# Attention maxima turned to rows by two whole-array products, shifts made by four one-row products

## The edit

The maxima of two batches are written into a mostly zero array `neg_wide`, in columns 0, 32, 64 and 96 of each query tile. Two products with the identity (`turn_maxima`) turn it, so that four partitions of a `score_t` bank hold the maxima as rows of 256 queries; ScalarE copies them to `max_rows` (`maxima_out`). Four products with a contraction of one row each, on rows 0, 32, 64 and 96 of TensorE, then shift both batches (`shift`), each over 512 columns into its own bank. The maxima are turned one visit ahead, after the projections, where `shift_whole` stood; the shifts of both batches stand before the projections.

```diff
+            pool.wait_ge(ones_made, 1)
+            pool.memset(neg_wide[:].bitcast(F32), 0.0).then_inc(ones_made, 1)
...
-            def shift(n, b, rows_of_first):
...
-                for s in range(seq_tiles):
+            def turn_maxima(n, c, to_bank):
+
+                pe.wait_ge(maxed, step_n(n, 2 * c + 2))
+                to = score_t_bank[to_bank]
                 for s in range(seq_tiles):
+                    m = nc.tensor.matmul(to[:, s * P:(s + 1) * P],
+                                         neg_wide[:, s, :], ident_r[:], start=True, stop=True, skip_group_check=True)
+                m.then_inc(rows_turned, 1)
+
+            def shift(n, c):
+
+                for r in range(2):
                     for hh in range(2):
...
-                        m = nc.tensor.matmul(to[:, :, s, at], neg_max[at, b, j:j + 1].broadcast_to([half_q, P]),
-                                             ident_r[at, None, at].broadcast_to([half_q, seq_tiles, half_q]),
...
-            def shift_whole(n, b):
...
+                        row = 32 * (2 * r + hh)
+                        to = score_t_of(2 * c + r, hh).rearrange("p (k q) -> p k q", q=seq)
+                        m = nc.tensor.matmul(to, ones_r[row:row + 1, :],
+                                             max_rows[row:row + 1, None, :].broadcast_to([1, seq_tiles, seq]),
+                                             start=False, stop=True, skip_group_check=True)
+                m.then_inc(shifted, 2)
...
             def score_visit(n, c, after, values=None):
 
-                late = values is not None and c == 1
-                if after is not None and not late:
+                opening, late = values is not None and c == 0, values is not None and c == 1
+                closing = after is None
+                if not (closing or opening or late):
                     score_rows(*after)
-                if values is None or c == 1:
+                if not opening:
                     pe.wait_ge(exped, step_n(n, 2 * c))
                 if values is None:
                     pe.wait_ge(inverted, visit_n(n, c) - 1)
+                if not (opening or closing):
+                    pe.wait_ge(rows_out, visit_n(n, c) + 1)
                 pe.wait_ge(qk_lo_out, proj_n(n, 2 * c + 2))
-                for r in range(2):
-                    if values is not None and c == 0:
-                        for hh in range(2):
-                            pe.wait_ge(*v_out_by(values, v_chunks - 4 + 2 * r + hh))
-                    score_keys(n, 2 * c + r)
-                    if r == 0:
-                        shift(n, 2 * c, 0)
-                        if late:
-                            score_rows(*after)
+                if opening:
+                    for j in (v_chunks - 4, v_chunks - 3):
+                        pe.wait_ge(*v_out_by(values, j))
+                score_keys(n, 2 * c)
+                if opening:
+                    for j in (v_chunks - 2, v_chunks - 1):
+                        pe.wait_ge(*v_out_by(values, j))
+                    turn_maxima(n, c, 2)
+                if opening or late:
+                    score_rows(*after)
+                if opening or closing:
+                    pe.wait_ge(rows_out, visit_n(n, c) + 1)
+                score_keys(n, 2 * c + 1)
+                if late:
+                    shift(n, c)
                 if after is not None:
                     score_rows(after[0], after[1] + 1)
-                shift(n, 2 * c, 1)
+                if not late:
+                    shift(n, c)
...
                 project_visit(kind, n, c, values is not None)
-                shift_whole(n, 2 * c + 1)
+                pe.wait_ge(exped, step_n(n, 2 * c) + 1)
+                turn_maxima(*((n, 1) if c == 0 else (n + 1, 0)), 1)
...
                 score_visit(last, 0, (last, 2))
-                shift_whole(last, 1)
                 weigh_visit(last - 1, 1, "scores")
+                pe.wait_ge(exped, step_n(last, 2))
+                turn_maxima(last, 1, 3)
                 score_visit(last, 1, None)
-                shift_whole(last, 3)
...
+            def maxima_out(n, c, from_bank):
+                act.wait_ge(rows_turned, visit_n(n, c) + 1)
+                nc.scalar.activation(max_rows[:], score_t_bank[from_bank][:, 0:seq], ACT.Copy).then_inc(rows_out, 1)
...
                 if projects:
                     qk_high(n + 1, 2 * c)
                     qk_high(n + 1, 2 * c + 1)
+                    maxima_out(*((n, 1) if c == 0 else (n + 1, 0)), 1)
                 exponentials(n, b + 1, first)
+                if not projects and c == 0:
+                    maxima_out(n, 1, 3)
...
-                nc.vector.tensor_reduce(neg_max[:, b, :], score[:].rearrange("p (u k) -> p u k", k=seq),
+                at = slice(64 * (b % 2), 64 * (b % 2) + 64)
+                to = neg_wide[:, :, at].rearrange("p s (h a) -> p h s a", a=32)[:, :, :, 0]
+                nc.vector.tensor_reduce(to, score[:].rearrange("p (h s k) -> p h s k", h=2, k=seq),
                                         AX.X, ALU.max, negate=True).then_inc(maxed, 1)
```

More of the change, by code:

```diff
@@ L101, in transformer_kernel @@
         ones = sb("ones", [P, 32])
-        neg_max = sb("neg_max", [P, batches, 2 * seq_tiles], F32R)
+        ones_r = sb("ones_r", [P, P], F32R)
+        neg_wide = sb("neg_wide", [P, seq_tiles, P], F32R)
+        max_rows = sb("max_rows", [P, seq], F32R)
         probs_t = sb("probs_t", [P, batches, 2, seq_tiles, seq])
@@ L147, in transformer_kernel @@
         shifted, exped, key_summed = sem("shifted"), sem("exped"), sem("key_summed")
-        keys_scored = sem("keys_scored")
+        rows_turned, rows_out = sem("rows_turned"), sem("rows_out")
+        ones_made = sem("ones_made")
         sum_made, pv_made, inverted = sem("sum_made"), sem("pv_made"), sem("inverted")
@@ L351, in _ @@
                                pattern=[[-1, P]], channel_multiplier=1).then_inc(ident_ready, 1)
-            pool.memset(ones[:], 1.0)
+            pool.memset(ones[:], 1.0).then_inc(ones_made, 1)
+            pool.wait_ge(ones_made, 1)
+            pool.memset(neg_wide[:].bitcast(F32), 0.0).then_inc(ones_made, 1)
+            pool.tensor_copy(ones_r[:].rearrange("p (a b) -> p a b", b=32),
+                             ones[:, None, :].broadcast_to([P, 4, 32])).then_inc(ones_made, 1)
             pool.wait_ge(ident_ready, 1)
@@ L560, in score_keys @@
                 return m
-            def shift(n, b, rows_of_first):
[L564 to L568, removed]
-                for s in range(seq_tiles):
-                    for hh in range(2):
[L571 to L574, removed]
-                        m = nc.tensor.matmul(to[:, :, s, at], neg_max[at, b, j:j + 1].broadcast_to([half_q, P]),
-                                             ident_r[at, None, at].broadcast_to([half_q, seq_tiles, half_q]),
-                                             start=False, stop=(rows_of_first == 1 and s == seq_tiles - 1),
-                                             skip_group_check=True)
-                m.then_inc((keys_scored, shifted)[rows_of_first], 1)
@@ L581, in shift_whole @@
-            def shift_whole(n, b):
-                pe.wait_ge(maxed, step_n(n, b) + 1)
-                for hh in range(2):
-                    to = score_t_of(b, hh).rearrange("p (k q) -> p k q", q=seq)
-                    for s in range(seq_tiles):
[L587 to L592, removed]
+            def turn_maxima(n, c, to_bank):
+                pe.wait_ge(maxed, step_n(n, 2 * c + 2))
+                to = score_t_bank[to_bank]
+                for s in range(seq_tiles):
+                    m = nc.tensor.matmul(to[:, s * P:(s + 1) * P],
+                                         neg_wide[:, s, :], ident_r[:], start=True, stop=True, skip_group_check=True)
+                m.then_inc(rows_turned, 1)
@@ L815, in _ @@
             pe.wait_ge(ident_ready, 2)
+            pe.wait_ge(ones_made, 3)
             for credit in (v_made, qk_made, wo_used, w_down_used, pv_made):
@@ L914, in attention @@
                 n = pair_n(L, kind, 0)
+                maxima_out(n, 0, 2)
                 visit(n, 0, 0, True, True, False)
@@ L1174, in _ @@
             norm_first()
+            dve.wait_ge(ones_made, 3)
             dve.wait_ge(cols_loaded, 16)
```

## What the kernel has to compute

```python
def _attention(x, cond, wq, wk, wv, wo, bo):      # 16 heads of 64
    q = (x @ wq).reshape(B, Sq, N_HEADS, D_HEAD)
    k = (cond @ wk).reshape(B, Sk, N_HEADS, D_HEAD)
    v = (cond @ wv).reshape(B, Sk, N_HEADS, D_HEAD)
    attn = jnp.einsum('bqhd,bkhd->bhqk', q, k) * D_HEAD ** (-0.5)
    attn = jax.nn.softmax(attn, axis=-1)
    out = jnp.einsum('bhqk,bkhd->bqhd', attn, v).reshape(B, Sq, N_HEADS * D_HEAD)
    return out @ wo + bo
h = _layernorm(x, g1, b1)
x = _attention(h, h, wq1, wk1, wv1, wo1, bo1) + x
h = _layernorm(x, g2, b2)
x = _attention(h, cond, wq2, wk2, wv2, wo2, bo2) + x
h = _layernorm(x, g3, b3)
a, gate = jnp.split(h @ w_ff1 + b_ff1, 2, axis=-1)
x = a * jax.nn.gelu(gate, approximate=False) @ w_ff2 + b_ff2 + x
```

## The kernel as it stood

| | |
|---|---|
| median of 3 runs | 656.65 us (654.13 to 659.89) |
| profiled execution | 660.65 us, span 658.7 us |
| granted TensorE clock, whole span | 0.986 |
| busy over the span | PE 94%, DVE 66%, POOL 50%, ACT 45% |
| one steady visit, 257.57 to 264.57 us | 7.00 us: PE 7.00, DVE 5.34, ACT 3.62, POOL 4.14 us busy |
| chain of work that ended last | PE 80%, SP's queue 7%, DVE 4%, ACT 2% |
| `weigh` (L612), 1024 products | 128.2 us busy |
| half shifts (L575), 512 products | 43.1 us busy |
| whole shifts (L588), 256 products | 41.0 us busy |
| maxima (L1054), 128 reductions | 156.0 us busy, 1218 ns each |

### Its profile

One profiled execution on the slowest core, in us unless ns is written; L12 is line 12 of the kernel. 1 busy time (PEld: TensorE's weight loads), 2 busy tenths in 40 slices (PEclk: granted clock), 3 DMA queues, 4 the chain that ended last, 5 costly groups with the idle time before them and its releaser, 6 DMA issues.

```text
span 658.7 us, 17059 instructions
## 1 busy us (share of the span) xinstructions
PE 616.6 (94%) x6237; PEld 493.7 (75%) x6237; DVE 435.8 (66%) x654; ACT 294.0 (45%) x417; POOL 331.8 (50%) x401
## 2 busy tenths in 40 slices
PE   4989999998989999997989999999798999999897
PEld 3777777777777787776767777877686787777787
DVE  6567777733867777733757777777267777777273
ACT  2645455430645445431445455454135455454132
POOL 4236656763256656763121556666522756666320
PEclk9999999998999999998979999999999999999999
DMA  5003433330003422340001133323301132222201
GB/s 176 16 26 90 121 103 87 106 103 24 16 23 89 125 78 71 100 121 22 1 3 33 35 104 101 116 80 97 102 7 33 34 104 72 82 72 73 72 6 33
DMA packets 70873, 45.43 MB, mean 69 GB/s; under 512 B 11120, under 2 KB 67440, under 8 KB 70832
## 3 DMA queue, kind: packets, MB, share of 16 engines
q1 hardware_dynamic: 69568, 44.08, 23.6%
q0 software_dynamic: 80, 0.39, 0.2%
q10 hardware_dynamic: 1184, 0.41, 0.2%
HBM read 10.76 MB, written 0.52 MB: 17 GB/s over the span
## 4 chain that ended last, share of the span: by engine, by line
PE 80%; SPq 7%; issue 5%; DVE 4%; ACT 2%; POOL 1%; DMA 1%; POOLq 0%; DVEq 0%; ACTq 0%
PE pv L612 16%; PE score_t L557 13%; PE score L542 6%; PE pv L473 6%; PE score_t L473 6%; SPq L296 6%; PE score L673 5%; PE score_t L600 5%; PE proj L473 4%; PE score_t L588 4%; PE score_t L575 3%; PE score_t L478 3%; PE pv L478 2%; PE proj L478 2%; PE score L473 1%
## 5 line engine op out<-in xcount | busy, mean ns | idle before, releaser
L410 POOL TENSOR_TENSOR key_sum<-probs_t 128x512 f32<-128x512 f32 x128 | 164.1, 1284 | 157.3 <-ACT probs_t L866 156.6
L1054 DVE TENSOR_REDUCE neg_max<-score 128x4 fp32r<-128x1024 f32 x128 | 156.0, 1218 | 46.4 <-PE score L542 46.3
L866 ACT ACTIVATE probs_t<-score_t 128x1024 f32<-128x1024 f32 x128 | 130.0, 1022 | 120.5 <-PE score_t L575 120.5
L1062 DVE RECIPROCAL inv_rows<-score_t 128x256 f32<-128x256 f32 x64 | 112.5, 1757 | 61.6 <-PE score_t L600 61.6
L612 PE MATMUL pv<-probs_t,v_pair 128*64 128x256 f32 x1024 | 128.2, 394 | 0.2 <-DMA v_pair<-v_sb 0.2
L872 ACT ACTIVATE heads_t<-pv 128x512 f32 (+1 forms) x64 | 38.3, 598 | 152.2 <-PE pv L612 152.2
L420 POOL TENSOR_TENSOR heads_t<-heads_t,inv_wide 128x512 f32 (+1 forms) x64 | 82.2, 1284 | 43.5 <-issue 25.7
L612 PEld LDWEIGHTS pv<-probs_t,v_pair 128*64 128x64 f32 x1024 | 69.4, 140 | 42.2 <-issue 14.4
L557 PE MATMUL score_t<-q_hi,k_lo 64*128 64x256 f32 x512 | 76.6, 293 | 4.7 <-ACT probs_t L866 4.5
L673 PE MATMUL score<-wo_sb,heads_t 128*128 128x128 f32 x512 | 63.4, 282 | 11.3 <-POOL heads_t L420 11.3
L557 PE MATMUL score_t<-q_lo,k_hi 64*128 64x256 f32 x512 | 73.0, 279 | 0.0
(11 more groups left out here) (106 smaller groups left out, 948.7 us busy)
## 6 DMA issues: line engine op xcount, KB each, us to landing
v_pair<-v_sb SPq DMA_DIRECT2D x64, 256.0 KB, 2.7
inv_wide<-inv_rows SPq DMA_DIRECT2D x512, 32.0 KB, 1.8
wq_raw<-in_wq_dram SPq DMA_DIRECT2D x8, 256.0 KB, 3.2
wo_sb<-in_wo_dram SPq DMA_DIRECT2D x8, 256.0 KB, 2.9
wv_raw<-in_wv_self_dram SPq DMA_DIRECT2D x4, 256.0 KB, 4.7
wk_raw<-in_wk_self_dram SPq DMA_DIRECT2D x4, 256.0 KB, 5.0
w_up_raw<-in_w_up_dram SPq DMA_DIRECT2D x4, 256.0 KB, 3.0
wv_raw<-in_wv_cross_dram SPq DMA_DIRECT2D x4, 192.0 KB, 2.6
```

The lines of the kernel that those rows point to most:

```text
L410: pool.tensor_tensor(key_sum[:, b], p[:, :, 0, :], p[:, :, 1, :], ALU.add).then_inc(key_summed, 1)
L866: nc.scalar.activation(probs_t[:, b].rearrange("p h k q -> p (h k q)"), score_t[:, (b % 2) * 1024:(b % 2 + 1) * 1024], ACT.Exp).then_inc(e ...
L1054: nc.vector.tensor_reduce(neg_max[:, b, :], score[:].rearrange("p (u k) -> p u k", k=seq), AX.X, ALU.max, negate=True).then_inc(maxed, 1)
L1062: nc.vector.reciprocal(inv_rows[:, c, :], score_t_bank[0][:, 0:2 * P]).then_inc(inverted, 1)
```

## A guess before measuring

TensorE looked saturated at 7.00 us a visit, with a second chain almost as long hiding nearly all of 38 us less TensorE work; -0.1 to +0.1 us a visit, -2 us in all, gave 654 us, range 641 to 667.

## Timing with the edit

Change in run time: +2.0%.

The changed kernel takes 671.83 us (667.54 to 672.34, 4 runs), the kernel before 658.27 us (654.13 to 661.14, 4 runs): ratio 1.0197, interval 1.0123 to 1.027. It is slower by 13.6 us between the medians; whether by more than 2% the interval leaves open. Slow runs, more than 1.5% above the fastest of their kernel, are left out of medians and ratios; there is one in what follows, of 679.79 us. The profiled execution took 671.79 us, with a span of 669.5 us against 658.7.

A forecast was written before the change was run, and what follows sets the result against it.

The forecast's parts named there:

- a second chain: In steady attention visits, maxima through second score rows, shift, exponential and K's low part to the weighing: almost as long as TensorE's 7.00 us.
- 0.6 us less TensorE work in a visit: Half and whole shifts removed, turning and one-row products added: counted as pure TensorE work, 38 us over 64 visits.
- the result of the shift lands perhaps 0.1 us later: The one-row products take about 0.25 us of TensorE's time, but their last result lands perhaps 0.1 us later than before.
- a visit changes by -0.1 to +0.1 us: Net forecast per attention visit, with nearly none of the 0.6 us of TensorE work expected as gain.
- the weighing could move to 255.55 us at best: Weighing, at 255.69 us before, held by K's low part ready at 255.50; 255.75 if the exponential starts later.
- the one-row products overlap on four tiles: Four one-row products of 512 columns run together on four row tiles, about 0.25 us of TensorE's time.
- the extra copy on ScalarE has room: The added ScalarE copy, about 0.4 us, fits behind the Q copy.
- small gain in closing visits, small loss in opening ones: Closing visits gain a little; opening ones lose a little waiting for the turned rows; -2 us in all.
- The bad case: One-row products don't overlap, take 0.9 us ahead of the exponential; visits grow some 0.6 us, near 690 us; slower overall 0.24.

## Review

### Why the prediction was wrong

The main cause: the first exponential of a visit starts 0.25 us later behind the second score rows, on a chain that had next to no room. The four one-row products work on four 32-row tiles, the score products ahead of them on 64-row tiles, and TensorE took 0.20 to 0.22 us more where that shape changes. The second score rows plus the shift now take 0.87 us (256.55 to 257.42 us), where score rows and half shift had taken 0.62 us (252.44 to 253.06). TensorE's own work did fall, from 7.00 to 6.72 us a visit, but all of that and more went into two waits, 0.18 us for the maxima and 0.25 or 0.16 us for K's low part. A steady visit went from 7.00 to 7.16 and 7.07 us in turn.

In the longer kind of visit it adds up like this. The second score rows start 0.05 us earlier in the visit than before, the exponential 0.26 us later behind them, and the weighing 0.06 us less behind the exponential: 0.15 us later in all (5.27 us into the visit against 5.12). In the other kind of visit it is 0.04 us earlier, 0.25 later, 0.14 less: 0.07 us.

- Forecast: a second chain (maxima, second score rows, shift, exponential, K's copy and low part, weighing) runs almost as long as TensorE's own work, so most of any saving there is lost. Right. With three of four products taken out of the first half shift and of the whole shift of the kernel before, 0.47 us less TensorE work a visit, the visit fell by only 0.17 us and the total by 11 us.
- Forecast: 1.1 us of products removed, 0.45 us added, 0.6 us less TensorE work in a visit. Mis-sized: it fell by 0.28 us. The first half shift and the whole shifts gave back 0.23 + 0.56 us, as counted. The turning costs 0.27 us, not 0.2. And where about 0.05 us was to be saved by putting the one-row products in place of the second half shift, 0.25 us was lost: 0.20 us by the change of shape ahead of them, 0.05 us by their longer stretch to the projections.
- Forecast: the result of the shift lands perhaps 0.1 us later, so a visit changes by -0.1 to +0.1 us. This is the step that failed, by size and not by path: the exponential began 1.09 and 0.99 us after the second score rows in the two kinds of visit, against 0.83 and 0.74, so 0.25 us later. The change of shape is no term in it. With the four shift products made in the 64-row shape of the score rows, they followed these after 0.22 us instead of 0.44; but with two of them on each tile they took 0.69 us instead of 0.43, and the visit stayed at 7.18 and 7.09 us.
- That a late exponential costs the changed kernel time is shown by a run of the changed kernel with the first exponential cut to half its work: its visits fell to 7.02 to 7.06 us, while the same cut left those of the kernel before at 7.00 to 7.01.
- Forecast: the weighing could move to 255.55 us at best. This takes it to start 0.05 us after K's low part; in every trace here where it waits for that, it starts 0.13 to 0.14 us after. So the slack was about 0.08 us smaller.
- Forecast: the one-row products overlap on four tiles. Right: four products of 512 columns took 0.51 us together.
- Forecast: the extra copy on ScalarE has room. Right for TensorE's next steps in a steady visit: it took 0.38 us behind the Q copy, and neither wait above is for it or for the exponential behind it.
- Forecast: small gain in closing visits, small loss in opening ones. The last three weighings of the four attentions took 2.2 us less, 99.5 us against 101.7, but this stretch varies by more than that among kernels with the same order of work (98.7 and 101.2 us in two variants of the changed kernel, 105.8 us in one of the kernel before), so no gain is shown. To the first weighing 1.8 us were lost; in two variants of the kernel before that stretch was itself 1.0 to 1.2 us longer. The loss has a cause in the trace: the first score rows of an attention now stand behind the first key products and the turning (34.05 us, before 32.19), and the projections of that visit began 2.1 us later.
- Forecast: 654 us, with 667 us as the upper end; that was passed by 5 us. The steady visits give 5.4 us of the 10.8 us between the profiled spans, and the stretches between attentions 5.8 us, for which the forecast had no term. At the same clock over the span (0.990) the two kernels' spans are 665.2 and 657.7 us, 7.5 us apart. The rest of the 13.6 us goes with a lower granted clock in the changed kernel's runs (0.975 to 0.990; the kernel before had 0.984 to 0.995 in the runs with a clock on record). In the profiled execution two stretches at mostly half speed lie between attentions, which took 149.2 us in it, while the kernel with one more pair of turning products, profiled at a clock of 0.999, took 141.8 us there. Whether the change itself brings the clock down isn't settled.
- The bad case, shifts that don't overlap, was put near 690 us; 0.6 us in 64 visits on top of the 656.65 us known then is 695 us. It didn't come.

What fell with the experiments is the idea that only the order is to blame. With the shift moved ahead of the second score rows the visit took 7.12 and 7.24 us. The exponential came earlier, but one more change of shape brought TensorE's own work to about 6.97 us, and it still waited for K's low part.

### What to carry to other kernels

Count a change of tile shape as an item of its own: small products that are cheap by their columns cost a stop wherever a neighbour uses another shape (here 0.2 us ahead of them; the stop behind them was there before). Read an engine's own work from the starts of its instructions and take the waits out by hand; a view that books the whole of a wait on the engine hides what is left to gain. Where a saving of one engine's work is to be cashed, find first how far the next chain lies behind (here 0.17 us a visit), by taking the work out altogether. And when new work is put on the path to a result that others wait for, compare when that result lands, not how long the engine is busy.

### What the runs showed of the hardware

- A change from 64-row to 32-row products cost 0.22 us: 0.44 us between the loads of four score products and the next group, against 0.22 us where the next group had the same shape (0.24 us in the kernel before). Back from the one-row products to 64-row ones it was 0.44 us from load to load.
- From 32-row products of 512 columns to whole-array products it was 0.43 us, about twice what the 512 columns of one whole-array product take in the projections (0.23 us). From 64-row to whole-array products it was 0.38 us behind a half shift, against 0.23 us for the same four products ahead of products of their own shape.
- Four one-row products on four row tiles, each writing its own bank, overlapped: 0.51 us for all of them, 504 ns on average for one. With two on each of two tiles they took 0.69 us to the next group instead of 0.43.
- The steady visits of the changed kernel came in pairs of 7.05 to 7.08 and 7.15 to 7.16 us, 47 of the 48 of them (one took 7.47 us). Totals of that kernel differed by 5 us from run to run, so a difference of 0.05 us a visit is read from the trace and not from the total.
